# VectorE's product reads the B row from SBUF instead of from a PSUM copy

### What does this kernel compute?

```python
def step(h, inp):
    u_t, d_t, B_t, C_t = inp
    h = jnp.exp(d_t[..., None] * A) * h + (d_t * u_t)[..., None] * B_t[:, :, None, :]
    return (h, jnp.einsum('bkdn,bkn->bkd', h, C_t))
_, ys = lax.scan(step, h0, (uL, dL, BL, CL))
```

### What does the change do?

The product reads `brep` where the DMA put it, and waits for that DMA itself. The copy on ScalarE, the semaphore `b_ready` and the bank `BB` are taken away. The DMA of the next row into a slot of `brep` waits for the product that last read the slot, where it waited for the copy. The product no longer waits for a bank to be free.

```diff
--- before.py
+++ after.py
@@ -46,10 +46,11 @@
 IN_G, OUT_G, UP_G, DOWN_G = (DI * 2 // 128) * NH, CT * NH, MT * NH, CT * NH
 LAYER_G = IN_G + OUT_G + UP_G + DOWN_G
 TAIL_G = NH + DT * NH + CT * NH
-FREE_A, FREE_B, FREE_H, FREE_C = 3, 1, 4, 4
+FREE_A, FREE_H, FREE_C = 3, 4, 4
 TURNED, PLAINS = ((1, 3), (1, 2, 3)), ((0, 2), (0,))
 PLAIN, TURNS = sum(map(len, PLAINS)), sum(map(len, TURNED))
 SCALED = 3
+FREE_B = PLAIN
 FREE_T, SLOTS_T = TURNS * DT, DT
 FREE_U = 2
 TC = HALF // 128
@@ -129,7 +130,7 @@
         s_small = sb("s_small", [128, 160])
 
         ps = ctx.enter_context(nc.psum_tensor("ps", [128, 8, HALF], F32))
-        Y0, A0, BB, CB = 0, 3, 6, 7
+        Y0, A0, CB = 0, 3, 7
         V = [6, 4, 5]
         MEAN = [0, 1]
         VAR = [2, 7]
@@ -208,7 +209,7 @@
         v_ready, v_abs, v_exp, v_w1, v_ln = sem("v_ready"), sem("v_abs"), sem("v_exp"), sem("v_w1"), sem("v_ln")
         v_step, v_sum, v_delta, v_du = sem("v_step"), sem("v_sum"), sem("v_delta"), sem("v_du")
         rows_ready = sem("rows_ready")
-        b_ready, bc_stored = sem("b_ready"), sem("bc_stored")
+        bc_stored = sem("bc_stored")
         b_copied = [sem(f"b_copied{q}") for q in range(PLAIN)]
         c_copied = [sem(f"c_copied{q}") for q in range(BODY)]
         bt_turned, bt_ready, turned, turn_ready = sem("bt_turned"), sem("bt_ready"), sem("turned"), sem("turn_ready")
@@ -229,7 +230,6 @@
         def _(sp):
             sp.sem_inc(out_stored, 16)
             sp.dma_start(cst[:, :], c_f32).then_inc(const_loaded, 16)
-            sp.sem_inc(b_ready, PLAIN)
             with sp.Fori(0, B) as b:
 
                 sp.wait_ge(out_stored, 16 + 16 * b)
@@ -272,7 +272,7 @@
                                     n = (pair * 2 + odd) * BODY + m
                                     if m in PLAINS[odd]:
                                         p = plain(odd, m)
-                                        sp.wait_ge(b_ready, gp * PLAIN + p + 1)
+                                        sp.wait_ge(mult_done, gp * PLAIN + p + 1)
                                         sp.sem_inc(space_seen, 1)
                                         sp.dma_start(brep[:, p, :], row(n)).then_inc(b_copied[p], 16)
                                     sp.wait_ge(hc_done, (gp * 2 + odd) * BODY + m + 1)
@@ -635,12 +635,6 @@
                         nc.scalar.activation(du_turned(kh)[:, bass.ds(c, 1), :].rearrange("p a d -> p (a d)"),
                                              ps[:, bank, 0:DI], ACT.Copy).then_inc(turn_ready, 1)
 
-                    def copy_b(p, gp):
-
-                        act.wait_ge(b_copied[p], 16 * (gp + 1))
-                        act.wait_ge(mult_done, gp * PLAIN + p + 1)
-                        nc.scalar.activation(ps[:, BB, :], brep[:, p, :], ACT.Copy).then_inc(b_ready, 1)
-
                     def scale_turned(kh, i, gp, t, c):
 
                         k, j = stage(kh)[:2]
@@ -688,10 +682,6 @@
                             if s < 3:
                                 for c in ((0, 1), (2,), (3,))[s]:
                                     scale_turned(kh, i, gp, 0, c)
-                            if s == 2 and not odd:
-                                copy_b(1, gp)
-                            elif s == 8 and not (last and kh + 1 == KH):
-                                copy_b(0 if odd else 2, gp + odd)
                             if odd and 3 <= s < 5:
                                 scale_turned(kh, i, gp, 1, 2 * s - 6)
                                 scale_turned(kh, i, gp, 1, 2 * s - 5)
@@ -700,8 +690,6 @@
                             if s == 7 and first and kh > 0:
                                 store_y(kh - 1)
 
-                    act.wait_ge(v_sum, it * DT + 1)
-                    copy_b(0, it * (BODIES_L // 2))
                     for q in range(KP):
                         act.wait_ge(bt_turned, KP * it + q + 1)
                         half = KP * NH * TC * N
@@ -863,9 +851,9 @@
                                 gu = it * US + kh * BODIES + i
 
                                 def times_b(nn):
-                                    dve.wait_ge(b_ready, PLAIN + gp * PLAIN + plain(odd, nn) + 1)
+                                    dve.wait_ge(b_copied[plain(odd, nn)], 16 * (gp + 1))
                                     dve.wait_ge(acc_done, gb * BODY + nn + 1)
-                                    dve.tensor_tensor(hb[:, nn, :, :], du(kh), spread(ps[:, BB, :], DT), ALU.mult)\
+                                    dve.tensor_tensor(hb[:, nn, :, :], du(kh), spread(brep[:, plain(odd, nn), :], DT), ALU.mult)\
                                         .then_inc(mult_done, 1)
 
                                 def scan(nn, d):
```

### What did one profiled run look like?

One profiled execution on the slowest core, in us unless ns is written; L12 is line 12 of the kernel. 1 busy time (PEld: TensorE's weight loads), 2 busy tenths in 40 slices (PEclk: granted clock), 3 DMA queues, 4 the chain that ended last, 5 costly groups with the idle time before them and its releaser, 6 DMA issues.

```text
span 27972.1 us, 396828 instructions
## 1 busy us (share of the span) xinstructions
PE 24576.2 (88%) x84024; PEld 12405.3 (44%) x84024; DVE 22303.0 (80%) x19728; ACT 20887.2 (75%) x36656; POOL 19258.6 (69%) x9940
## 2 busy tenths in 40 slices
PE   8888888888888888888888888888888888888888
PEld 4444444444444444444444444444444444444444
DVE  8877777777887777777788777777778777777777
ACT  8777777777777777777777777777777777777777
POOL 7766666666766666666676666666677666666666
PEclk9999999999999999999999999999999999999999
DMA  2222222221222222222122222222212222222222
GB/s 76 65 64 65 65 65 65 65 65 61 75 66 65 65 65 65 65 65 65 60 76 66 64 65 65 65 65 65 65 61 76 66 65 65 65 65 65 65 65 61
DMA packets 938690, 1836.37 MB, mean 66 GB/s; under 512 B 105616, under 2 KB 105744, under 8 KB 931088
## 3 DMA queue, kind: packets, MB, share of 16 engines
q1 hardware_dynamic: 936464, 1811.33, 21.1%
HBM read 1788.89 MB, written 22.02 MB: 65 GB/s over the span
## 4 chain that ended last, share of the span: by engine, by line
PE 36%; DVE 21%; issue 18%; ACT 16%; POOL 7%; DVEq 2%; ACTq 1%; POOLq 0%; DMA 0%; SPq 0%
PE ps L401 16%; DVE hb L888 11%; PE ps L316 8%; PE ps L394 6%; POOL hb L1069 5%; ACT scaled L653 4%; DVE y L830 4%; DVE hb L868 3%; ACT a_side L682 3%; ACT ps L682 2%; ACT y L628 2%; PE ps L357 1%; PE ps L306 1%; PE ps L348 1%; PE ps L300 1%
## 5 line engine op out<-in xcount | busy, mean ns | idle before, releaser
L1069 POOL TENSOR_TENSOR hb<-hb,crep 128x1536 f32<-128x1536 f32 x4608 | 15894.4, 3454 | 1476.6 <-DVE hb L888 1281.4
L401 PE MATMUL ps<-hb,cst 128*128 128x512 f32 x27648 | 13387.3, 622 | 1535.8 <-POOL hb L1069 908.0
L401 PEld LDWEIGHTS ps<-hb,cst 128*128 128x128 f32 x27648 | 5098.6, 198 | 6792.0 <-issue 5496.5
L653 ACT ACTIVATE scaled<-xnr,bt 128x384 f32<-128x384 f32 x11520 | 6723.4, 603 | 0.0
L682 ACT ACTIVATE a_side<-work,a_neg 128x512 f32<-128x512 f32 x8640 | 6104.2, 713 | 339.9 <-DVE hb L888 329.1
L888 DVE TENSOR_TENSOR_SCAN hb<-a_side,carry,ps 128x512 f32<-128x512 f32 x4320 | 5232.9, 1261 | 862.3 <-PE ps L394 853.9
L888 DVE TENSOR_TENSOR_SCAN hb<-a_side,ps 128x512 f32<-128x512 f32 x4320 | 4980.7, 1203 | 1136.0 <-PE ps L394 1042.4
L394 PE MATMUL ps<-cst,scaled 128*128 128x128 f32 x34560 | 4741.9, 279 | 583.4 <-DVE hb L888 487.7
L1065 POOL COPY carry<-hb 128x3 f32 x2304 | 434.2, 188 | 6828.0 <-DVE hb L888 6827.8
L394 PEld LDWEIGHTS ps<-cst,scaled 128*128 128x128 f32 x34560 | 3951.2, 142 | 2444.9 <-issue 1139.6
L682 ACT ACTIVATE ps<-work,a_neg 128x512 f32<-128x512 f32 x5184 | 3519.2, 679 | 1498.0 <-DVE hb L888 1440.2
(11 more groups left out here) (118 smaller groups left out, 18571.9 us busy)
## 6 DMA issues: line engine op xcount, KB each, us to landing
crep<-rows_bc SPq DMA_DIRECT2D x4608, 256.0 KB, 3.1
brep<-rows_bc SPq DMA_DIRECT2D x1728, 256.0 KB, 3.3
wout<-w_out SPq DMA_DIRECT2D x36, 1641.0 KB, 7.1
wscan<-w_scan SPq DMA_DIRECT2D x36, 870.0 KB, 4.5
win<-w_in SPq DMA_DIRECT2D x36, 785.0 KB, 4.6
rows_bc<-xd SPq DMA_DIRECT2D x144, 128.0 KB, 2.0
x<-x_in SPq DMA_DIRECT2D x4, 768.0 KB, 5.9
out<-x SPq DMA_DIRECT2D x4, 768.0 KB, 4.4
```

The lines of the kernel that those rows point to most:

```text
L401: mm = pe.matmul(ps[:, Y0 + d, :], ident, hb[:, m, d, :], start=start, stop=stop)
L653: nc.scalar.activation(scaled[:, u % SCALED, c, :], du_turned(kh)[:, c, :], ACT.Copy, scale=bt[:, bass.ds(((k * NH + j) * TC + c) * N + i ...
L1069: pool.tensor_tensor(hb[:, nn, :, :], hb[:, nn, :, :], spread_c(crep, nn), ALU.mult)\
```

### What were the times without the change?

| what | us |
|---|---|
| time, median of 3 runs | 27973.67 |
| the profiled execution's own time | 27973.9 |
| span of the profiled execution | 27972.1 |
| TensorE (PE) busy | 24576.2 (88%) |
| VectorE (DVE) busy | 22303.0 (80%) |
| ScalarE (ACT) busy | 20887.2 (75%) |
| GpSimd (POOL) busy | 19258.6 (69%) |
| chain that ended last, shares of the span | PE 36%, DVE 21%, issue 18%, ACT 16%, POOL 7% |

### What was predicted before the run?

The scan was taken to bound the kernel, 1152 bodies 18.1 us apart with GpSimd busy 16.7 us; mutual waits of VectorE and GpSimd, net 1.8 us per body, add 2070 us to give 30050 us. Predicted 30000 us, 28950 to 31200.

### Did it help?

Slower: a run takes 6.0% more time than it did.

| | before | after |
|---|---|---|
| time, median | 27974.12 us (4 runs, 27960.78 to 27983.85) | 29652.91 us (4 runs, 29646.61 to 29663.57) |
| ratio to before, 95% interval | | 1.0603 (1.059 to 1.0616) |
| span of the profiled execution | 27972.1 us | 29654.8 us |

The account below looks back on a forecast made before the run.

Parts of the forecast that it names:

- The undisturbed product costs the same from SBUF: VectorE's second SBUF operand costs nothing by itself: 96x1024 took 1219 ns with both in SBUF, 1215 ns with one in PSUM.
- VectorE waits about half a GpSimd product each time, some 2.5 us per body: VectorE's product, coming at any point of a 3454 ns GpSimd product, waits half of it, 1.5 times per four-state body.
- GpSimd is held 2.6 us per body: GpSimd stands 1.5 x 1.7 us per body of four states behind VectorE's products, becoming 19.3 us of work.
- the floor: Lower bound on the scan's body: GpSimd's 19.3 us of work, +1.2 us per body, 29350 us in all.
- Part of it falls into idle time, net 1.8 us per body, 30050 us: Idle time absorbs part of both engines' waits; 1.8 us taken over 1152 bodies adds 2070 us, giving 30050 us.
- VectorE has little slack: VectorE, 80% busy over the whole span, was said to have little slack beside GpSimd's 16.7 us per body.
- The upper bound: Both engines' waits in a row give 20.9 us per body and some 31100 us.
- ScalarE's relief, if there were no exclusion, gives 0.4 us per body and 27500 us: Strongest opposing case: without exclusion, ScalarE's 0.9 us relief and the bank's wait return about 0.4 us per body; faster 0.12.

### Why the forecast held, and which of its terms were off

**The main cause.** The kernel became 1679 us slower because VectorE's product by the B row now has both operands in SBUF, and such an operation and a GpSimd operation exclude each other: the later one stands until the earlier is done. This is shown. With the operand moved alone, and ScalarE's copy left in place, the kernel took 29746.11 us against 27981.34 us; with the copy taken away and the operand left in PSUM it took 27849.15 us. So the operand's place costs some 1804 us and the lost copy gives back 132 us. VectorE's product rose from 1738 to 3298 ns and fell back to 1741 ns when GpSimd's large products were cut to three elements a partition.

**The undisturbed product costs the same from SBUF.** The prediction took this from two groups of VectorE instructions of 96x1024, 1219 and 1215 ns, that ran while GpSimd was idle. Right: 1741 against 1737 ns with GpSimd nearly idle.

**VectorE waits about half a GpSimd product each time, some 2.5 us per body.** The step assumed that the product comes at any point of a GpSimd product of 3454 ns. Measured: 3298 - 1738 = 1560 ns a product, and 1.5 products a body, 2.3 us; the products took from 1722 ns, no wait, to 5049 ns, nearly a whole GpSimd product of wait. Right in mechanism and nearly in size.

**GpSimd is held 2.6 us per body.** Measured: 2423 us over 1152 bodies, 2.1 us. The estimate let every VectorE product hold GpSimd for its full length; on average it held it for 2423/1728 = 1.4 us. Why it was less was not separated; one way would be that a GpSimd operation comes up when the product is already under way and is held for the rest of it alone. GpSimd's work per body is now 21692.5/1152 = 18.8 us, where 19.3 us were forecast as the floor.

**Part of it falls into idle time, net 1.8 us per body, 30050 us.** The net loss was 1679/1152 = 1.46 us per body. This term was sized too high by 0.34 us, some 390 us over the kernel, and it is why the time came out 347 us under the forecast, which was rounded to 30000 us. What gave time back is mostly VectorE's waits for TensorE's transposes in the scans, which fell from 1896 to 1080 us; in all, its idle time before scans fell by 975 us, 0.85 us per body, from 2251.7 to 1276.5 us. The prediction said that VectorE has little slack and did not price those waits, though they stood in the profile before. Its 1.8 us was picked between two bounds and not worked out, so that it came this near is partly luck. The upper bound was added up wrongly, too: 18.1 us and both waits in a row, 2.5 and 2.6 us, give 23.2 us and not 20.9, so some 33850 us and not 31100.

**ScalarE's relief, if there were no exclusion, gives 0.4 us per body and 27500 us.** The size was wrong. Without the exclusion, in the kernel with the copy gone and the operand in PSUM, the change gave 132 us, 0.11 us per body, and 27849.15 us. ScalarE's copies had taken 1024 us, but nearly all of that is off the path: in that kernel ScalarE's waits for VectorE's scans before its exponentials grew from 1769 to 2595 us, by 826 us. The freed time turned into waiting.

### What carries over to other kernels?

A copy into PSUM that looks like pure overhead may be what keeps VectorE to one SBUF operand while GpSimd works. VectorE's scans here, which read one tile from SBUF and one from PSUM, kept their length within 5 ns. Before dropping one, count how much of the time GpSimd is busy beside that instruction: here 592 ns of ScalarE, almost all off the path, was traded for 1560 ns on VectorE and some 1400 ns on GpSimd. A wait of this kind shows as longer instructions and not as idle time, so compare minimum, median and maximum of a line between two traces, and look whether its ends fall in step with the other engine's.

### What did the hardware show that was not expected?

- Small GpSimd operations pay as much as large ones. The copy of 128x3 rose from 188 to 569 ns in the mean. Its median stayed at 188 ns and its maximum is 1742 ns, the length of one VectorE product: most copies were not held, and those that were waited for up to a whole product; it alone grew by 878 us over the kernel, more than the 780 us of GpSimd's large product.
- The loss on VectorE (2696 us) and on GpSimd (2423 us) does not add up. The two engines stand in turn, and the span grew by 1683 us, since 975 us of VectorE's former idle time was used up first.
- With GpSimd's product cut to three elements a partition, VectorE's product never waited measurably (maximum 1756 ns), yet GpSimd's small operations were still held (the cut product took 411 ns in the mean, against 197 ns with the operand in PSUM), at no visible cost to the time: with GpSimd's product cut to three elements in both, the kernel with the change was 199 us faster than the one without.
